# Attention on one core: the softmax maximum from rounded keys and queries, one head on each row half of the array

### What does this kernel compute?

```python
x = group_norm(hidden)                                  # 32 groups
q, k, v = x @ wq.T + bq, x @ wk.T + bk, x @ wv.T + bv   # 1024 x 512, 8 heads of 64
scores = einsum('bhid,bhjd->bhij', q * scale, k)        # 1024 x 1024 for each head
probs  = softmax(scores, axis=-1)
ctx    = einsum('bhij,bhjd->bhid', probs, v)
out    = ctx @ wo.T + bo                                # then layer norm (first block), residual
```

### What was edited?

Each maximum step now takes both heads: two matmuls of 64 rows each, of the rounded keys and queries alone, one on each row half of the array and each into its own bank of `max_ps`. One reduction reads both banks. A unit has 8 such steps in place of 16, with another placement in the half steps, and a step waits for the reduction of the step before it, as there is one pair of banks. The third bank (`gen_ps`) is no longer used for maxima, the wait for the low part of the keys is gone from the maximum steps, and the two halves' maxima are joined by one instruction.

```diff
--- before.py
+++ after.py
@@ -47,12 +47,11 @@
 STEPS = 2 * KT
 RING = 8
 ADDS = 2 * (KT - 1)
-MAX_STEPS = 2 * 2 * HALF // P
+MAX_STEPS = 2 * HALF // P
 MAX_HALF = MAX_STEPS // 2
 
 
-MAX_AFTER = ((0, 0, 0, 0, 1, 3, 1, 1, 1, 2, 1, 2, 1, 2, 1, 0),
-             (0, 0, 0, 0, 1, 3, 1, 1, 1, 2, 1, 2, 1, 2, 1, 0))
+MAX_AFTER = (0, 0, 0, 0, 1, 1, 0, 1, 1, 1, 0, 1, 1, 1, 0, 0)
 K_AFTER = (2, 18)
 K_HIGH_AFTER = ((5, 6), (21, 22))
 K_LOW_AFTER = ((6, 7), (22, 23))
@@ -79,8 +78,7 @@
 
 
 def max_steps_after(u, h):
-    after = MAX_AFTER[u % 2]
-    return range(sum(after[:h]), sum(after[:h + 1]))
+    return range(sum(MAX_AFTER[:h]), sum(MAX_AFTER[:h + 1]))
 
 
 def k_splits(u, h, after):
@@ -101,7 +99,7 @@
 
 
     quarters = CT * (KT - 2)
-    start, end = (quarters * i // (MAX_STEPS + 2) for i in (m, m + 1))
+    start, end = (quarters * i // (MAX_STEPS + 1) for i in (m, m + 1))
     return range(start, quarters if m == MAX_STEPS - 1 else end)
 
 
@@ -195,9 +193,6 @@
         k_ps = psum("k_ps", [P, HALF])
         gen_ps = psum("gen_ps", [P, HALF])
 
-        max_banks = (max_ps[:, 0, :], max_ps[:, 1, :], gen_ps[:, :])
-
-
         k_acc = count("k_acc", 2 * PAIRS, 2)
         q_acc = count("q_acc", UNITS, 1)
         v_acc = count("v_acc", KT, 2)
@@ -452,19 +447,18 @@
 
                 def max_step(b, u, m):
 
-                    half, it, head = m // MAX_HALF, m // 2 % QUERY_TILES, m % 2
-                    if m < 2:
-                        pe.wait_ge(q_high.sem, q_high.at(layer, b, 2 * u + head + 1))
+                    half, it = m // MAX_HALF, m % MAX_HALF
+                    if m == 0:
+                        pe.wait_ge(q_high.sem, q_high.at(layer, b, 2 * u + 2))
                     if m % MAX_HALF == 0:
                         pe.wait_ge(k_high.sem, k_high.at(layer, b, 4 * (u // 2) + 2 * half + 2))
-                        pe.wait_ge(k_low_done.sem, k_low_done.at(layer, b, 4 * (u // 2) + 2 * half + 2))
-
-                    pe.wait_ge(max_done.sem, max_done.at(layer, b, MAX_STEPS * u + max(m - 2, 0)))
-                    if m % 3 == 2:
-                        fill_gen((max_done, max_done.at(layer, b, MAX_STEPS * u + m + 1)))
-                    pe.matmul(max_banks[m % 3], q_both[:, u % 2, head, columns_of(it)],
-                              k_parts[:, u // 2 % 2, head, columns_of(half, HALF)], start=True, stop=True)\
-                        .then_inc(max_acc.sem, 1)
+
+                    pe.wait_ge(max_done.sem, max_done.at(layer, b, MAX_STEPS * u + m))
+                    for head in range(2):
+                        mm = pe.matmul(max_ps[:, 1 - head, :], q_both[OWN[head], u % 2, head, columns_of(it)],
+                                       k_parts[OWN[head], u // 2 % 2, head, columns_of(half, HALF)],
+                                       start=True, stop=True)
+                    mm.then_inc(max_acc.sem, 1)
 
                 def max_rows(b, u):
 
@@ -843,22 +837,19 @@
                         .then_inc(v_done.sem, 1)
 
                 def row_max(b, u, m):
-                    half, it, head = m // MAX_HALF, m // 2 % QUERY_TILES, m % 2
+                    half, it = m // MAX_HALF, m % MAX_HALF
                     dve.wait_ge(max_acc.sem, max_acc.at(layer, b, MAX_STEPS * u + m + 1))
                     if m == 0:
                         dve.wait_ge(max_both.sem, max_both.at(layer, b, u))
-                    nc.vector.tensor_reduce(half_max[:, half, it, head:head + 1], max_banks[m % 3],
+                    nc.vector.tensor_reduce(half_max[:, half, it, :], max_ps[:, :, :],
                                             AX_X, ALU.max, negate=True).then_inc(max_done.sem, 1)
 
                 def both_halves(b, u):
 
                     dve.wait_ge(max_done.sem, max_done.at(layer, b, MAX_STEPS * (u + 1)))
                     dve.wait_ge(mt_acc.sem, mt_acc.at(layer, b, u))
-                    for head in range(2):
-                        col = MAX_ROWS[head][0]
-                        op = nc.vector.tensor_tensor(neg_max[:, :, col], half_max[:, 0, :, head],
-                                                     half_max[:, 1, :, head], ALU.min)
-                    op.then_inc(max_both.sem, 1)
+                    nc.vector.tensor_tensor(neg_max[:, :, 0:D + 1:D], half_max[:, 0, :, :], half_max[:, 1, :, :],
+                                            ALU.min).then_inc(max_both.sem, 1)
 
                 def split_max(b, u):
                     for head in range(2):
```

### What did one profiled run look like?

The page is one execution under the profiler, slowest core; times in us unless marked ns, Lnnn a source line. Parts: engine busy times, 40 slices in busy tenths (PEclk is TensorE's granted clock), DMA queues, the critical chain, the costliest instruction groups (busy, mean ns, idle before and its releaser), DMA issues.

```text
span 4675.7 us, 68565 instructions
## 1 busy us (share of the span) xinstructions
PE 4482.9 (96%) x17344; PEld 2461.3 (53%) x17344; DVE 3487.1 (75%) x5532; ACT 2297.6 (49%) x3681; POOL 2478.9 (53%) x1940
## 2 busy tenths in 40 slices
PE   7999999999999999999989999999999999999999
PEld 5555465554655546555455454555546555465554
DVE  6877878778777786777867678586786767768676
ACT  4545545455453554535545445353553535445354
POOL 4636636366363663636626546364663636646365
PEclk9999999999999999999989999999999999999999
DMA  2010010200101001020020100101001010110101
GB/s 74 19 60 28 21 58 19 60 28 21 58 19 60 28 24 55 19 60 28 26 93 23 53 31 28 51 24 62 28 26 53 19 60 28 44 35 26 60 23 50
DMA packets 126921, 184.10 MB, mean 39 GB/s; under 512 B 8848, under 2 KB 74512, under 8 KB 125968
## 3 DMA queue, kind: packets, MB, share of 16 engines
q1 hardware_dynamic: 126480, 179.00, 11.7%
HBM read 145.42 MB, written 33.55 MB: 38 GB/s over the span
## 4 chain that ended last, share of the span: by engine, by line
PE 74%; DVE 16%; issue 8%; ACT 1%; POOL 1%; DVEq 0%; DMA 0%; ACTq 0%; SPq 0%; POOLq 0%
PE acc_ps L500 13%; PE max_ps L528 10%; PE scores_ps L486 10%; PE k_ps L403 8%; PE scores_ps L488 7%; PE q_ps L403 7%; DVE half_max L850 6%; PE max_ps L465 5%; DVE inv_sum L879 4%; PE k_ps L448 4%; PE q_ps L448 3%; PE k_ps L512 2%; PE gen_ps L465 2%; DVE wqk L760 2%; PE gen_ps L474 2%
## 5 line engine op out<-in xcount | busy, mean ns | idle before, releaser
L1073 POOL TENSOR_TENSOR e_sum<-e_sum,e 128x512 f32<-128x512 f32 x1536 | 2064.1, 1369 | 215.0 <-ACT e L685 214.7
L685 ACT ACTIVATE e<-scores_ps 128x512 f32<-128x512 f32 x2048 | 1195.4, 596 | 1069.6 <-PE scores_ps L488 955.0
L1070 POOL TENSOR_TENSOR e_sum<-e 128x512 f32<-128x512 f32 x256 | 330.3, 1293 | 1644.7 <-ACT e L685 1644.7
L850 DVE TENSOR_REDUCE half_max<-max_ps 128x1 f32<-128x512 f32 x1408 | 948.4, 684 | 266.1 <-PE max_ps L465 230.3
L500 PE MATMUL acc_ps<-e,v 128*64 128x512 f32 x4096 | 1104.6, 618 | 0.0
L486 PE MATMUL scores_ps<-q_both,k_sets 128*128 128x512 f32 x2048 | 903.7, 441 | 54.9 <-ACT e L685 51.5
L488 PE MATMUL scores_ps<-q_low,k_sets 128*128 128x512 f32 x2048 | 803.9, 393 | 0.0
L486 PEld LDWEIGHTS scores_ps<-q_both,k_sets 128*128 128x128 f32 x2048 | 383.1, 187 | 786.6 <-ACT e L685 699.8
L465 PE MATMUL max_ps<-k_sets,q_both 128*128 128x512 f32 x1408 | 559.2, 397 | 24.8 <-issue 23.0
L879 DVE RECIPROCAL inv_sum<-k_ps 128x128 f32<-128x128 f32 x512 | 485.5, 948 | 21.2 <-PE k_ps L512 18.2
L674 ACT ACTIVATE q_low<-gen_ps 1x512 fp32r<-1x512 f32 x256 | 150.4, 588 | 668.9 <-PE gen_ps L474 665.8
(11 more groups left out here) (73 smaller groups left out, 4160.0 us busy)
## 6 DMA issues: line engine op xcount, KB each, us to landing
wqk_raw<-in_wqk SPq DMA_DIRECT2D x134, 256.0 KB, 2.6
x_in<-in_x SPq DMA_DIRECT2D x64, 512.0 KB, 3.4
x_in<-middle SPq DMA_DIRECT2D x64, 512.0 KB, 3.5
x_res<-in_x SPq DMA_DIRECT2D x64, 256.0 KB, 2.9
middle<-y_out SPq DMA_DIRECT2D x64, 256.0 KB, 2.4
x_res<-middle SPq DMA_DIRECT2D x64, 256.0 KB, 3.0
out<-y_out SPq DMA_DIRECT2D x64, 256.0 KB, 2.0
heads_out<-in_x SPq DMA_DIRECT2D x4, 512.0 KB, 7.0
```

Source lines behind the costliest of these rows:

```text
L685: nc.scalar.activation(e[:, h % RING, :], scores_ps[:, h % 2, :], ACT.Exp).then_inc(exp_done.sem, 1)
L850: nc.vector.tensor_reduce(half_max[:, half, it, head:head + 1], max_banks[m % 3], AX_X, ALU.max, negate=True).then_inc(max_done.sem, 1)
L1070: nc.gpsimd.tensor_tensor(total, e[:, head, :], new, ALU.add).then_inc(sum_done.sem, 1)
L1073: nc.gpsimd.tensor_tensor(total, total, new, ALU.add).then_inc(sum_done.sem, 1)
```

### How long did it take before?

| what | value |
|---|---|
| time, median of three | 4679.96 us |
| span of the profiled execution | 4675.7 us |
| TensorE busy | 4482.9 us (96%) |
| VectorE busy | 3487.1 us (75%) |
| GpSimd busy | 2478.9 us (53%) |
| ScalarE busy | 2297.6 us (49%) |
| maximum matmuls, busy (L465, 1408 + 640 of them) | 559.2 + 252.9 us |
| maximum reductions, busy (L850, 1408 + 640 of them) | 948.4 + 435.9 us |

### What was predicted before the run?

TensorE was taken to bound the unit loop. Per unit, -0.1 (matmuls) + 1.95 (reduction waits) - 0.5 (transposes) = 1.35 us, for 112 units 150 us, first units next to nothing: 4820 us, range 4640 to 4960.

### Did it help?

Change in run time: +6.9%.

The changed kernel takes 5002.26 us (median of four runs, 4992.26 to 5010.14) against 4679.58 us: 1.0687 times as long, 95% interval 1.0675 to 1.07.

A forecast was written before the change was run, and what follows sets the result against it.

The forecast's parts named there:

- the price of a pair: Maximum step in the unit loop: a row-half pair takes about 0.45 us, as much as the two matmuls it replaces.
- the first units: Each image's first unit, with value projections between its maximum steps: adds next to nothing.
- The wait for the reduction: TensorE's maximum steps in the unit loop wait for the reduction before, now both banks are one buffer: 1.95 us per unit.
- the two places with a stall of 0.85 us: Half steps 7 and 8, and 11 and 12: 1.75 us turnaround against 0.92 us between steps; TensorE stalls about 0.85 us twice.
- The 0.25 us that were to be lost at two further steps: Behind half steps 8 and 12 of a unit: TensorE stalls a little, 0.25 us together.
- Given back at the transposes: End of the maxima in a unit: they end a half step earlier, so the transposes' wait goes, 0.5 us per unit.
- 0.1 us was to be saved: Maximum matmuls of a unit: pairs in place of the sixteen matmuls save 0.1 us per unit, taken as likeliest.
- The strongest way to the other side: Row pairs run together, change for nothing, save 1.8 us per unit; stalls grow to 2.2 us; near 4640 us; faster 0.20.

### Why the prediction had the direction right and the size wrong

The direction held: slower, by TensorE waiting for the reduction of the step before. The main cause of the measured 322.7 us is that TensorE waits ahead of the maximum steps, 252 us more than before in the trace, because a step now needs the one pair of banks and both heads' queries at once. On top of that the row halves, which were to save time, cost some. Moving the steps apart took 108 us off, and then moving the first step behind a value step another 82 us; with both, 131 of the 323 us were left.

The forecast of 4820 us fell short by 182 us at three steps: the wait for the second head's queries, which the sum left out; the price of a pair, set too low; and the first units, put at nothing. The wait for the reduction was set too high, which offset part of this. Point by point, for the 112 units within an image, where 1.35 us each were forecast and 2.42 us measured:

- *Waits for the reduction, forecast 1.95 us per unit.* The mechanism was right, and so were the two places with a stall of 0.85 us, the step right behind another. In the units TensorE stood idle for 234.7 us ahead of maximum matmuls, and 79.0 of them go to the queries below; the other 156 us, 1.4 us per unit, are this wait. A reduction took 1.22 us (forecast 1.2), but one wait was 0.66 us instead of 0.85, as the pair and its surroundings took 1.1 us instead of 0.92. The 0.25 us that were to be lost at two further steps, each behind a value step, don't show: in the timeline of a unit no wait stands there.
- *The wait for the second head's queries, not forecast at all.* This step is missing from the sum. The old first step needed one head; the new one needs both, and ScalarE finishes the second 0.75 us too late: 79.0 us over 112 units, 0.7 us each. The change's `if m == 0` wait named it.
- *A pair's price, forecast 0.45 us with all its changes.* This is the term that was mis-sized. The forecast added 0.1 us for the entry and 0.1 us behind it to the start distance of one full matmul; but the start behind a pair comes after 0.43 us by itself, and the two changes come on top: 0.63 us between full matmuls (1.09 us from the score matmul ahead to the second one behind, of which 0.46 us would pass without a pair) against 0.47 us for the two matmuls replaced. Ahead of a step on column halves, which pays an entry anyway, it is 0.42 us (0.75 us from the score matmul to that step, of which 0.33 us would pass without). 4.3 pairs of a unit stand in the first kind of place and 3.7 in the second (ahead of three value steps and, in five of seven units, of the summing step behind half step 9). That makes 4.3 us per unit against 3.7 us for the sixteen matmuls before: 0.6 us lost where 0.1 us was to be saved. The Trainium skill, "TensorEngine Tiling (Array Packing)", section "Key Properties", says that changing the tiling mode drains TensorE; the trace agrees, with starts 0.32 to 0.33 us apart at the entry where undivided ones are 0.23 us apart.
- *Given back at the transposes, forecast 0.5 us.* Right: that wait fell from 64.4 to 4.6 us.
- *The first units, forecast to add next to nothing.* They added 59.7 us, 3.7 us each. Three things are in it. In the second block the second step waits for a late first reduction: TensorE was idle for 20.4 us of the first units, against 1.9 us before. Every pair stands between full matmuls: the first image's first unit, at a clock of 1.00 and without a wait, took 21.4 us instead of 20.0 (lines below, before and after), which makes some 22 us over sixteen. And 14 of the 16 ran with a mean clock below 1.00, against 5 before; by clock and length of each, an estimate of 25 us.

```profile
42.50:62.50 20.00, 20.00 (x90) 16.49 (x89) 14.42 (x24) 0.00 (x0) 0.00 (x0) 1.00 0.00 1
```
```profile
43.10:64.50 21.40, 21.40 (x89) 14.47 (x89) 13.83 (x15) 0.00 (x0) 0.00 (x0) 1.00 0.01 1
```

The four points on the units make 2.2 of the 2.42 us. The rest fits two things that none of them holds: a stretch of lower clock in six of the sixteen images (a mean of 0.98 to 0.99), and a loss of 0.73 us where the trace counts 0.66 us as idle: a pair that waits starts 1.05 us behind the score matmul ahead of it, and one that doesn't 0.32 us. The prediction's sums slip twice, without weight for the outcome: 0.1 + 0.43 + 1.2 is 1.73 and not 1.75, and 150 us on 4680 make 4830 and not 4820.

The strongest way to the other side, pairs that run together and change the array for nothing, was half right: they run together, but the change is not free.

The terms don't stand alone, which the sum assumed. With the row halves undone in the changed kernel the time rose by 23 us, and with both moves made first by 40 us, because the second of two full matmuls starts later, delays the reduction and with it the next step. Row halves with the old three banks cost 347 us, one reduction over one pair of banks with full rows 344 us, both together 323 us. These don't add up, and they are not two parts of one whole: the first divides the array in 11 places of a unit instead of 8, the second keeps the wait for both heads' queries.

What the clock cost isn't isolated by a run. The mean granted clock of 0.987 over 5008.3 us against 0.995 over 4675.7 us leaves about 65 and 23 us of time ungranted; the difference of some 40 us is an upper estimate, as it counts idle time as well.

### What carries over to other kernels?

Merging two buffers into one to save instructions turns the reader's full time into a turnaround that must fit between two uses; measure that interval at each place where the uses stand closest, and move them apart first. A pair of half-height matmuls that stands alone between full ones gains nothing, as each visit pays for its entry and its exit; whether several of them in a row would pay, no run here shows. When one step is merged from two, look at every wait it inherits: it starts when the later of its inputs is there.

### What did the runs show of the hardware that was not expected?

Two matmuls on different row halves started 0.01 us or less apart and took 0.50 us each in place of 0.39 us. The start behind them came after 0.43 us, nearly as long as the two full matmuls that they replaced (0.46 us).

The clock has two levels (1.2 and 2.4 GHz), and a mean between them is a stretch at the lower one. In the second block's images behind the first, what went ahead of the lower clock in a first unit was TensorE's wait for the late first reduction. Where that wait was absent or short, before the change (0.7 us at most) and with the row halves alone in the kernel before (none), the clock was 1.00 in all fourteen of these first units. With one pair of banks the wait was 1.9 to 3.9 us, and a mean clock of 0.87 to 0.93 stood in all seven with the change, in six of seven with the steps moved apart, in two of seven with both moves, in none with full rows in the changed kernel, and in four of seven with full rows and both moves. So the wait alone does not decide it, and neither does the division of the array. Here is the thirteenth image's first unit: with full rows in the changed kernel, with the row halves alone in the kernel before, and with full rows and both moves:

```profile
3790.90:3814.30 23.40, 20.95 (x88) 16.34 (x89) 13.67 (x15) 0.00 (x0) 0.00 (x0) 1.00 0.05 17
```
```profile
3805.50:3832.00 26.50, 26.50 (x88) 15.30 (x89) 14.52 (x24) 0.00 (x0) 0.00 (x0) 1.00 0.04 17
```
```profile
3665.50:3692.50 27.00, 23.69 (x89) 18.31 (x90) 13.68 (x15) 0.00 (x0) 0.00 (x0) 0.87 0.06 24
```

The first shows a wait without the slower clock: 23.4 us, 2.4 us of them idle. The second shows the division without a wait: 26.5 us, all busy, for sixteen lone steps. The third shows a wait and the slower clock on an undivided array: 27.0 us, 3.3 us of them idle. In the first block the images behind the first have a break of some 3 us ahead of the unit in every kernel, and first units below 1.00 occur before the change too (0.87 to 0.93 in five of seven). Why the clock falls behind one such wait and not behind another is open.
